# Attention in four row-tiled groups per block, with the outputs dealt out singly

## What was changed

The change gives the row-tiled products fixed banks: 0 to 3 for the transposed scores, 4 to 7 for the scores. In each of four steps of a round, one `scores_less_maxima` and one `scores` stand together, and the projections, transposes and one group of outputs fill the gap behind them, in banks of these eight that are free again. The outputs of each head group go to bank 1 and are copied by themselves, four copies of 100 columns in place of one of 400. The exponentials are dealt as three strips and one, the ring of probabilities has two buffers in place of three, and the output tile `att` has two in place of one. The waits and the lists of ScalarE and VectorE follow the new order.

```diff
-        STRIPS, RING = 4, 3
+        STRIPS, RING = 4, 2
...
-        att = sb("att", [P, HG, S])
+        att = [sb(f"att{u}", [P, HG, S]) for u in range(2)]
...
-        SCORES = ((4, 6), (4, 1), (2, 0), (1, 6))
-        TURNED = ((2, 0), (6, 2), (1, 6), (2, 0))
-        OUTPUTS, XT, QUERIES, BACK, ATT, Y, MAXIMA = 4, 4, 5, 3, 4, 4, 7
-        KEYS, VALUES, V_ORDER = (0, 3), (1, 6, 5), (0, 2, 1)
+        TURNED, SCORES = 0, 4
+        EARLY_STRIPS = ((0, 3), (3, 4))
+        KEYS, VALUES, OUTPUTS = (3, 3), (4, 4, 3), 1
+        XT, QUERIES, BACK, ATT, MAXIMA, Y = 6, 3, 4, 5, 6, 4
...
+        def exponentials_by(i, j):
+            return min(HG * i + j + 1, HG * B)
+
+        def maxima_by(i, j):
+            return min(HG * (i + 1) + j + 2, HG * B)
...
             def exponential(b, c, h):
                 act.wait_ge(t_psum, HG * b + c + 1)
                 at_least(act, o_psum, HG * b + c + 1 - RING)
-                nc.scalar.activation(probsT[(HG * b + c) % RING][:, 2 * h:2 * h + 2, :], pair(TURNED, c, h)[0:KC, :, 0:3 * S],
+                first, end = EARLY_STRIPS[h]
+                nc.scalar.activation(probsT[(HG * b + c) % RING][:, first:end, :], banks[0:KC, TURNED + first:TURNED + end, 0:3 * S],
                                      ACT.Exp, scale=-1.0).then_inc(p_ready[h], 1)
 
-            def att_out(b):
-                act.wait_ge(o_psum, HG * b + HG)
-                at_least(act, y_psum, b)
-                nc.scalar.copy(att[:], banks[:, OUTPUTS, 0:HG * S].rearrange("p (c s) -> p c s", c=HG)).then_inc(att_ready, 1)
+            def att_out(b, c):
+                act.wait_ge(o_psum, HG * b + c + 1)
+                at_least(act, y_psum, b - 1)
+                nc.scalar.copy(att[b % 2][:, c, :], banks[:, OUTPUTS, 0:S]).then_inc(att_ready, 1)
 
             def attnT_out(b):
                 act.wait_ge(attnT_psum, b + 1)
-                nc.scalar.copy(attnT, banks[:, ATT, 0:KT * S].rearrange("p (k s) -> p k s", k=KT)).then_inc(attnT_ready, 1)
+                nc.scalar.copy(att[b % 2][:, 0:KT, :], banks[:, ATT, 0:KT * S].rearrange("p (k s) -> p k s", k=KT)).then_inc(attnT_ready, 1)
...
             for i in range(-3, B + 1):
                 here, after, later, before = valid(i), valid(i + 1), valid(i + 2), valid(i - 1)
-                if before:
-                    att_out(i - 1)
                 if i == B:
                     roots(EARLY, B - 1, 2)
                 if here:
+                    exponential(i, 0, 1)
                     exponential(i, 0, 0)
-                    exponential(i, 0, 1)
                 if after:
                     keys_out(i + 1, 1, 0)
                     keys_out(i + 1, 1, 1)
-                if later:
-                    keys_out(i + 2, 0, 0)
+                if before:
+                    att_out(i - 1, 3)
+                if i % 2 and valid(i + 3):
+                    xnT_out((i + 3) // 2)
                 if here:
                     exponential(i, 1, 1)
                     exponential(i, 1, 0)
-                if i % 2 and valid(i + 3):
-                    xnT_out((i + 3) // 2)
+                if valid(i + 3):
+                    queries_out(i + 3)
+                if here:
+                    att_out(i, 0)
+                    exponential(i, 2, 1)
+                    exponential(i, 2, 0)
                 if later:
+                    keys_out(i + 2, 0, 0)
                     keys_out(i + 2, 0, 1)
                 if here:
-                    exponential(i, 2, 0)
-                if valid(i + 3):
-                    queries_out(i + 3)
+                    att_out(i, 1)
                 if before:
                     attnT_out(i - 1)
-                if here:
-                    exponential(i, 2, 1)
                 if i == AT_ROOT:
                     input_roots()
                 if i == EARLY + 1:
                     roots(0, EARLY, 1)
                 if here:
+                    exponential(i, 3, 1)
                     exponential(i, 3, 0)
-                    exponential(i, 3, 1)
+                    att_out(i, 2)
...
             for i in range(-3, B):
-                after, before = valid(i + 1), valid(i - 1)
+                after, later, before = valid(i + 1), valid(i + 2), valid(i - 1)
                 if 1 <= i <= AT_ROOT:
                     take_input_statistics(i - 1)
                 if i == EARLY + 1:
@@ -576,36 +578,37 @@
                 if 0 <= i < AT_ROOT:
                     input_statistics(i, 0)
                 if after:
-                    maxima(i + 1, 0, 0)
-                    maxima(i + 1, 0, 1)
+                    maxima(i + 1, 1, 0)
                     maxima(i + 1, 1, 1)
-                    maxima(i + 1, 1, 0)
                     values_out(i + 1, 0)
-                if before:
-                    divide(i - 1)
                 early_output(i, 1)
                 if after:
                     maxima(i + 1, 2, 0)
                     maxima(i + 1, 2, 1)
                 if before:
-                    add_output(i - 1)
+                    divide(i - 1)
                 if 0 <= i < AT_ROOT:
                     input_statistics(i, 1)
                 early_output(i, 2)
                 if after:
                     maxima(i + 1, 3, 0)
                     maxima(i + 1, 3, 1)
+                    values_out(i + 1, 1)
+                    take_maxima(i + 1)
+                if later:
+                    maxima(i + 2, 0, 0)
+                if after:
                     values_out(i + 1, 2)
+                if later:
+                    maxima(i + 2, 0, 1)
                 if before:
+                    add_output(i - 1)
                     statistics(i - 1)
+                if before:
                     aggregate(i - 1)
-                if after:
-                    take_maxima(i + 1)
                 if 0 <= i < AT_ROOT:
                     input_statistics(i, 2)
                 early_output(i, 3)
-                if after:
-                    values_out(i + 1, 1)
...
                 if c == 0:
                     pe.wait_ge(q_ready, b + 1)
-                    pe.wait_ge(k_ready[0], 2 * b + 2)
-                    at_least(pe, v_ready, 3 * b)
+                    at_least(pe, v_ready, 3 * (b - 1) + 2)
+                    at_least(pe, attnT_ready, b - 2)
                     at_least(pe, less_ready, 2 * b)
-                    at_least(pe, att_ready, b - 1)
                 if c == 1:
-                    pe.wait_ge(max_ready[0], HG * b + 1)
-                    at_least(pe, p_ready[0], HG * (b - 1) + 1)
-                    at_least(pe, p_ready[1], HG * (b - 1) + 1)
+                    at_least(pe, x1_ready, b - 2)
                 if c == 2:
-                    pe.wait_ge(k_ready[1], 2 * b + 2)
-                    at_least(pe, p_ready[0], HG * (b - 1) + 3)
+                    pe.wait_ge(v_ready, 3 * b + 1)
+                    if b % 2 == 0 and valid(b + 2):
+                        pe.wait_ge(xnT_ready, (b + 2) // 2 + 1)
+                if c == 3:
                     at_least(pe, attn_ready, b - 1)
-                    if b + 1 < B:
-                        pe.wait_ge(k_ready[0], 2 * b + 4)
-                    if b == 0:
-                        pe.wait_ge(v_ready, 1)
-                if c == 3:
-                    for h in range(2):
-                        pe.wait_ge(max_ready[h], HG * b + 3)
-                    at_least(pe, p_ready[1], HG * (b - 1) + 3)
+                if half == 0:
+                    pe.wait_ge(k_ready[g], 2 * b + 2)
+                for h in range(2):
+                    at_least(pe, max_ready[h], HG * b + c)
                 for r in range(STRIPS):
-                    done = nc.tensor.matmul(banks[0:S, bank_of(SCORES, c, r), 0:KV], qT[b % 2][strip(r), half, g, :], kT[b % 2][strip(r), half, g, 0:KV],
+                    done = nc.tensor.matmul(banks[0:S, SCORES + r, 0:KV], qT[b % 2][strip(r), half, g, :], kT[b % 2][strip(r), half, g, 0:KV],
                                             start=True, stop=True)
...
             def scores_less_maxima(b, c):
                 g, half = place_of_head(c)
-                after = valid(b + 1)
+                for h in range(2):
+                    at_least(pe, p_ready[h], HG * b + c)
+                at_least(pe, att_ready, HG * b + c - 1)
                 if c == 0:
                     pe.wait_ge(less_ready, 2 * b + 1)
-                    if b == 0:
-                        for h in range(2):
-                            pe.wait_ge(max_ready[h], HG)
-                    for h in range(2):
-                        at_least(pe, p_ready[h], HG * b)
+                    pe.wait_ge(v_ready, 3 * b + 3)
                 if c == 1:
                     pe.wait_ge(less_ready, 2 * b + 2)
-                    if after:
-                        pe.wait_ge(max_ready[1], HG * (b + 1) + 2)
+                    if valid(b + 1):
                         pe.wait_ge(k_ready[1], 2 * b + 4)
-                    else:
```

(142 more changed lines are left out.)

2 lines of the change are left out of this document (removed).

## The computation

```
def _L0_xattn_ref(query, key, value, Wq, bq, Wk, bk, Wv, bv, Wo, bo):
    scale = HEAD_DIM ** (-0.5)
    q = (query @ Wq.T + bq).reshape(B, -1, HEADS, HEAD_DIM)
    k = (key @ Wk.T + bk).reshape(B, -1, HEADS, HEAD_DIM)
    v = (value @ Wv.T + bv).reshape(B, -1, HEADS, HEAD_DIM)
    scores = jnp.einsum('bqhd,bkhd->bhqk', q, k) * scale
    attn = jax.nn.softmax(scores, axis=-1)
    out = jnp.einsum('bhqk,bkhd->bqhd', attn, v).reshape(B, -1, DIM)
    return out @ Wo.T + bo

x = x + jnp.tanh(g_xattn[0]) * _L0_xattn_ref(_layernorm(x, axis=-1), ctx_1024, ctx_1024, ...)
```

## Where the time went without the edit

| what | value |
|---|---|
| time, median of 3 | 3122.64 us |
| the profiled execution's own time | 3121.97 us |
| its span | 3120.2 us |
| mean granted TensorE clock, share of full | 0.949 |
| TensorE matmuls busy, 100 to 500 us | 396.93 us of 400 |
| VectorE busy, 100 to 500 us | 247.60 us of 400 |
| ScalarE busy, 100 to 500 us | 199.91 us of 400 |

### One profiled run, no edit

The page is one execution under the profiler, slowest core; times in us unless marked ns, Lnnn a source line. Parts: engine busy times, 40 slices in busy tenths (PEclk is TensorE's granted clock), DMA queues, the critical chain, the costliest instruction groups (busy, mean ns, idle before and its releaser), DMA issues. The chain is left out here.

```text
span 3120.2 us, 74831 instructions
## 1 busy us (share of the span) xinstructions
PE 2808.4 (90%) x31384; PEld 1645.2 (53%) x31385; DVE 1373.0 (44%) x2656; ACT 808.8 (26%) x2070; POOL 836.2 (27%) x759
## 2 busy tenths in 40 slices
PE   6999999899999999999999999999999973018998
PEld 4666666633444444444444444388999942007555
DVE  5666656523333332332333333364333366986311
ACT  3554555421111111111111111121222266372121
POOL 2111111002222222323222222234555430004343
PEclk9999999899999999999999999999999987559899
DMA  6100101120000000000000000051233262006243
GB/s 213 63 27 28 31 26 30 56 96 25 18 24 18 25 17 18 25 17 25 18 18 24 18 24 18 27 207 43 48 47 48 43 197 78 0 1 215 54 128 65
DMA packets 78399, 164.25 MB, mean 53 GB/s; under 512 B 11787, under 2 KB 51567, under 8 KB 73110
## 3 DMA queue, kind: packets, MB, share of 16 engines
q1 hardware_dynamic: 53588, 104.04, 10.5%
q0 software_dynamic: 21456, 40.57, 6.0%
q10 hardware_dynamic: 3074, 15.45, 1.3%
HBM read 119.63 MB, written 40.37 MB: 51 GB/s over the span
## 5 line engine op out<-in xcount | busy, mean ns | idle before, releaser
L1065 PE MATMUL gru_ps_rz<-whh,scratch 128*32 128x512 f32 x6400 | 705.7, 593 | 0.0
L867 POOL TENSOR_TENSOR scratch<-scratch 128x1024 f32<-128x1024 f32 (+3 forms) x246 | 369.4, 1526 | 781.1 <-DVE stat L881 611.3
L1065 PEld LDWEIGHTS gru_ps_rz<-whh,scratch 128*32 128x32 f32 x6400 | 207.0, 110 | 438.2 <-issue 420.9
L1070 PE MATMUL gru_ps_n<-whh,scratch 128*32 128x256 f32 x6400 | 363.6, 379 | 0.0
L1000 DVE TENSOR_TENSOR scratch<-scratch,state 128x256 f32<-128x256 f32 x100 | 63.0, 630 | 652.2 <-ACT scratch L1027 652.2
L1070 PEld LDWEIGHTS gru_ps_n<-whh,scratch 128*32 128x32 f32 x6400 | 206.9, 110 | 181.1 <-issue 60.0
L472 DVE TENSOR_REDUCE att_neg_max<-att_banks 100x2 f32<-100x722 f32 x256 | 221.2, 906 | 132.2 <-PE att_banks L699 132.2
L1027 ACT ACTIVATE scratch<-gru_ps_rz 128x512 f32<-128x512 f32 x100 | 59.7, 597 | 827.7 <-PE gru_ps_rz L1065 827.7
L389 ACT ACTIVATE att_probsT<-att_banks 121x600 f32<-121x600 f32 x256 | 161.6, 670 | 187.1 <-PE att_banks L741 187.1
L1046 PE MATMUL gru_ps_rz<-wih,scratch 128*32 128x512 f32 x1600 | 191.6, 597 | 1.8 <-POOL scratch L968 1.8
L2375 PE MATMUL e_ps_g<-align_reach,ident 32*121 32x101 f32 x64 | 10.9, 327 | 197.0 <-DVE align_reach L2181 195.4
(11 more groups left out here) (396 smaller groups left out, 4284.0 us busy)
## 6 DMA issues: line engine op xcount, KB each, us to landing
table<-in_w SPq DMA_DIRECT2D x16, 1024.0 KB, 6.9
states<-state SPq DMA_DIRECT2D x100, 128.0 KB
scratch<-states SPq DMA_DIRECT2D x25, 512.0 KB, 3.6
whh<-in_whhT POOLq DMA_DIRECT2D x8, 1536.0 KB, 19.7
att_c_in<-in_ctxT SPq DMA_DIRECT2D x32, 363.0 KB, 3.1
dist_ctx<-in_ctxT SPq DMA_DIRECT2D x32, 363.0 KB, 4.2
align_ctx<-in_ctx_rows SPq DMA_DIRECT2D x32, 363.0 KB
whh<-in_guT ACTq DMA_DIRECT2D x8, 1024.0 KB, 12.0
```

What stands on the lines that cost most here:

```text
L867: done = nc.gpsimd.tensor_tensor(last.prod[:, row:row + rows, :], a, b, ALU.mult)
L1065: last = nc.tensor.matmul(ps_rz[quarter(q), :], stateT[:, 32 * c:32 * c + 32], rz_columns(whh, c, q), start=False, stop=(c == GC - 1))
L1070: last = nc.tensor.matmul(ps_n[quarter(q), 0:GQ], stateT[:, 32 * c:32 * c + 32], n_columns(whh, c, q), start=(c == 0), stop=(c == GC - 1))
```

## Measured

The edit cost 1.1% of the run time.

The changed kernel takes 3156.48 us (median of four runs, 3152.81 to 3159.77) against 3122.47 us before (3121.09 to 3123.45): a ratio of 1.0109, 95% interval 1.0093 to 1.0125, or 34 us slower. Of these, 30.3 us lie in the attention: the first transposes of the stage behind it start at 651.0 us in place of 620.8 (so the attention ends there, and not within the first 570 us as said above). What follows the attention takes 2497.8 to 2504.7 us in all profiles of this study, in no order that goes with the changes.

The account below looks back on a forecast made before the run. TensorE was taken to bound the attention, busy 99.25 of 100 us. Stalls of 0.75 us per block, less the small gains, net about +0.45 us, or +14 us over 32 blocks: 3136 us, range 3108 to 3156.

Parts of the forecast that it names:

- The direction: Whole kernel: slower, chance 0.58, against 0.15 for within 0.2% and 0.27 for faster by over 0.2%.
- the largest wait: End of a block: the next block's first group waits until head group 2's outputs are copied, a stall of 0.45 us.
- 1.0 us where the order leaves 0.6: Last outputs to next block's first group: half the outputs' time, copy and way back make 1.0 us; the order leaves 0.6.
- The wait of the output projection for the maxima: Output projection: waits for half of the maxima with only one values product between, 0.15 us.
- The wait of the third scores for the division: Third scores group of a block: waits for the division, 0.15 us.
- about +0.45 us per block, or +14 us over 32: Attention: net of new stalls and gains per block, slower by 0.45 us, or 14 us over 32 blocks.
- waits of 0.75 us: TensorE, per block: stalls of 0.45 us at the last outputs, 0.15 us at the projection and 0.15 us at the third scores.
- lost old waits: TensorE, per block: waits of the old order that vanish may be worth 0.1 to 0.2 us.
- 0.4 us for the gathering: Row-tiled groups gathered from seven into four: three groups fewer give about 0.4 us per block.
- 0.2 us for the outputs: Outputs as four single groups: two more groups, with a tiling change at each end, give back some 0.2 us per block.
- The feared way to the faster side: Six fewer row-tiling changes, each costing 0.2 us more than starts show, outweigh the stalls: about 3110 us; faster had chance 0.27.

## Afterwards

### Why the prediction missed the size

The change made the kernel 34 us slower, 3156.48 against 3122.47 us. The main cause is waits that the new order puts on TensorE. With the same products and banks, but the last outputs of a round put ahead of the output projection, the gap behind the third pair of row-tiled groups (the third gap) reordered on TensorE and VectorE, and VectorE's normalization moved, the kernel took 3132.05 us: 24.4 of the 34 us are such waits, with about 1.6 us in them for a lower clock that followed one of them. Another 4.9 us are table loads of ScalarE, which the new order leaves uncovered in two rounds: with the roots of these rounds left out as well, the time was 3127.19 us. Of the last 4.7 us, 3.0 lie in the attention: its last round, where little is left to fill the gaps and TensorE waits 5.4 us for exponentials in place of 2.0 us, takes 4.0 us more than before, and 1.0 us is won ahead of it. The rest lies behind the attention, where the profiles differ by up to 7 us among themselves.

- **The direction and the largest wait were right.** The prediction said that the last outputs of a round, followed at once by the next round's first row-tiled group, would stall it for 0.45 us, because the copy between them has nothing to cover it. It is 0.60 us: the starts are 1.25 us apart where other outputs hand over after 0.65 us. The copy was foreseen at 0.23 us and took 0.24 us; the outputs were put at 0.62 us and are listed with 0.72 us, and the way back to TensorE, an estimate of 0.1 us that no row gave, is 0.21 us. (The prediction's 1.0 us where the order leaves 0.6 would make 0.4 us, not 0.45.) The wait of the output projection for the maxima was put at 0.15 us and is 0.24 us. The wait of the third scores for the division was put at 0.15 us; the group ahead of them takes 0.82 us where others take 0.72 us, so it is about 0.1 us by the starts; no run took it away.
- **The step that failed is the net of "about +0.45 us per block, or +14 us over 32".** A round grew by 0.93 us, from 17.75 to 18.68 us. The prediction set waits of 0.75 us against a gain of 0.3 us or more from fewer row-tiled groups and lost old waits. Both terms were off. The waits that the reordering took away are 0.96 us (18.68 us against 17.72 us), since two in the third gap were overlooked: the fourth pair's first row-tiled group waits for the copy of the outputs of head group 1, and the scores behind it for the subtraction of the maxima. Reordering that gap took 0.36 us off each round. The gain is 0.03 us (17.72 us against 17.75 us before), or about 0.13 us if the wait for the division, which is still in the reordered kernel, is set aside: plain rounds are 0.16 us shorter than before, those with the transposes of x 0.09 us longer.
- **What gathering the row tiling saves, the single outputs spend.** With those waits out, the eight row-tiled groups of a plain round take 6.07 us against 6.54 us before; this counts small waits of before. But the outputs take 2.63 us as four groups against 2.35 us as two pairs, 0.28 us more, and keys, values, queries and output projection together 0.18 us more. The prediction had 0.4 us for the gathering and 0.2 us for the outputs. A count of the groups in the traces gives the likely reason. A change of tiling is where a group on row strips, on column strips or on the full array follows a group of another kind. Changes to and from row tiling fell from 14 to 8 a round, but changes between the full array and the outputs' column strips rose from 1 to 7, because the outputs, which stood next to row-tiled groups, now mostly stand alone between full-array groups. All changes are 15 a round before and 15 after, and 16 with the outputs ahead of the projection. A full-array group ahead of any such change hands over 0.06 to 0.10 us later: keys after 1.42 us, and after 1.33 us where another full-array group follows; queries after 0.84 us, and after 0.78 us where another follows. No run changed the number of changes alone.
- **The two rounds with square roots were not in the sum.** A table load for the root and one back for the exponential, 1.28 us each, stand right ahead of exponentials that free the bank of the next values product. TensorE waits 1.87 us in each of the two rounds, where before the loads cost it nothing, and in the first one the granted clock was 0.50 for 3.4 us behind the wait, so that this round grew by 3.25 us and the other by 1.67 us. The Trainium skill ("ScalarE: Activation LUTs", section "What ACT_TABLE_LOAD costs") gives 1283 ns for the load and about 1380 ns of draining more for every switch. The trace agrees with the first and shows no such second part here: the root starts 0.01 us after its load has ended and the exponential 0.02 us after the second one.
- **The feared way to the faster side did not come.** The prediction's way to a faster kernel needed each change to and from row tiling to cost 0.2 us more than the starts show, 1.2 us a round for six changes fewer (38 us over 32 rounds, which off 3136 us makes about 3098 us, not 3110). With these six fewer and the four waits out, the round is 0.03 us shorter, so row tiling hid no such cost beyond that of the other changes. A cost hidden in every change of tiling, of whatever kind, could not show here, as there are no fewer of them.

Why taking the largest wait away brought so little is part of the cause. With the last outputs moved ahead of the projection alone, that wait was gone in every round, and the kernel still took 3153.18 us. VectorE normalizes a later element at the end of the round; in every other round GpSimd adds a bias and masks the queries at that moment, and the normalization then takes 1.97 us. The 0.60 us stall had covered this; without it the maxima came late, and every other round lost 0.52 us of what the swap won. So did the later of the two rounds with roots, by 2.50 us: there the granted clock was 0.50 for 6.8 us, where the changed kernel had kept 1.00. With the third gap reordered too, the time was 3141.59 us, and when the normalization was then moved to where GpSimd is idle, it took 0.40 us, the loss was gone, the clock stayed at 1.00 in both rounds with roots, which gave 3.0 us of the fall, and the time fell to 3132.05 us.

### What to carry to other kernels

In a fixed order, the last item of a gap is the one whose copy nobody covers: follow each group's result to the first group that needs its bank or its copy, and add up what the list has in between, for every gap and also for the few rounds that contain something else, such as a table load. Judge a gathering of groups by starts, with the waits taken out, and count the changes of tiling of every kind, since what it saves at one kind it may spend at another. And when one wait is removed and the time stays, look for the engine that had been using that wait to catch up, and read the granted clock of the very rounds that you compare.

### What the runs showed of the hardware

A normalization of 100x256 on VectorE took 0.40 us alone, 0.90 us beside GpSimd's masking of queries before the change, and 1.17 or 1.97 us after it, beside GpSimd's addition of a bias alone or the addition and the masking; it then ended about 0.15 us after the last of these (326.87 against 326.71 us with the outputs ahead of the projection). The Trainium skill ("SBUF — State Buffer", section "Who interferes with whom") says that a `tensor_scalar` in a mode with two ports shares a pair of ports with GpSimd, and that whoever comes second is blocked until the other is done. The end times agree with it; by the recorded starts the normalization came 0.27 us before the addition, but GpSimd's issue of a transfer stood ahead of both.

TensorE's granted clock fell from 1.00 to 0.50 for 3.4 us in the changed kernel after a wait of 1.87 us for an exponential, and did not after the same wait in a later round; with the order mended it stayed at 1.00 after waits of 2.25 us.

A group of outputs on column strips hands over after 0.65 us by itself and after 1.17 us for two together, so that a group by itself costs some 0.07 us more.
